# Reordering the first batch's preparation in the last stage of a two-block decoder kernel

### What is the reference?

```python
x = x + _L1_attn_ref(_layernorm(x, axis=-1), ...)                  # fast weights
x = x + _L1_xattn_ref(_layernorm(x, axis=-1), ctx_2048, ...)       # softmax attention over the context
x = x + _L1_ffn_ref(_layernorm(x, axis=-1), lut, gate_idx, up_idx, down_idx)

def _L1_xattn_ref(query, key_value, Wq, bq, Wk, bk, Wv, bv, Wo, bo):
    Q = query @ Wq.T + bq                                          # 16 heads of 16
    K = key_value @ Wk.T + bk
    V = key_value @ Wv.T + bv
    ...
    attn = jax.nn.softmax(scores, axis=-1)                         # scores = Q K^T / sqrt(16)
    ctx = jnp.einsum('bhst,bhtd->bhsd', attn, V)
    return ctx @ Wo.T + bo
```

### Which lines change?

1. At the end of the experts stage, VectorE does the last slice of the table work (`lut_work`) before the last two additions to x instead of behind them.
2. The load of the first context leaves SyncE's queue, where it stood behind nine small constants, and becomes ScalarE's first instruction in the stage. ScalarE and TensorE wait for the constants at step 15 instead of at the start of the stage.
3. GpSimd waits for the first normalized x before it clears `v_all`.
4. In `steps_alone` the key and value steps stand at other places among the query steps: from 15.5, 23.1, 28.05 on for the keys, 30.05, 36.1 and 44.1 on for the values, instead of one by one from 14 on.
5. SyncE sends the query parts, and the query stack of group 0, between the key stacks of groups 0 and 1 instead of behind both.

```diff
                 passes(body)
                 lut_work(SLICES - 2)
+                lut_work(SLICES - 1)
                 for b in range(2):
                     add_y(PASSES - 1, HALVES - 1, b)
-                lut_work(SLICES - 1)
...
-        steps_alone = sorted(range(GROUPS * STEPS), key=lambda s: s - KV_STEPS.start + 14 if s in KV_STEPS else s)
+        ALONE_KV = ((46, 15.5, 0.45), (56, 23.1, 0.9), (61, 28.05, 0.5), (65, 30.05, 0.4), (69, 36.1, 0.3), (72, 44.1, 0.05))
+
+        def place_alone(s):
+
+            if s not in KV_STEPS:
+                return s
+            first, at, apart = [piece for piece in ALONE_KV if piece[0] <= s][-1]
+            return at + (s - first) * apart
+
+        steps_alone = sorted(range(GROUPS * STEPS), key=place_alone)
...
             def _(sp):
                 for t, src in consts_list:
                     sp.dma_start(t[:], src).then_inc(const_in.sem, 16)
-                sp.dma_start(ctxT[:], d["ctxT"][0].rearrange("(k p) s -> p k s", p=P)).then_inc(ctx_in.sem, 16)
...
-                    for g in range(2):
-                        for half in range(2):
-                            stack_k(i, g, half)
+                    for half in range(2):
+                        stack_k(i, 0, half)
                     write_q(i)
                     stack_q(i, 0)
+                    for half in range(2):
+                        stack_k(i, 1, half)
                     for g in range(1, GROUPS):
                         stack_q(i, g)
...
                         if s == 7:
-
+                            pool.wait_ge(*norm_ready(i, 1))
                             pool.memset(v_all[:], 0.0).then_inc(v_set.sem, 1)
...
             def _(act):
-                act.wait_ge(const_in.sem, 16 * len(consts_list))
+                act.dma_start(ctxT[:], d["ctxT"][0].rearrange("(k p) s -> p k s", p=P)).then_inc(ctx_in.sem, 16)
...
                 def ahead(i):
                     for s in steps_alone:
+                        if s == 15:
+                            act.wait_ge(const_in.sem, 16 * len(consts_list))
                         ahead_step_at(i, s)
                     act.wait_ge(v_set.sem, 2)
...
                 pe.wait_ge(weights_in.sem, 16 * loads)
-                pe.wait_ge(const_in.sem, 16 * len(consts_list))
...
                 def ahead(i):
                     for s in steps_alone:
+                        if s == 15:
+                            pe.wait_ge(const_in.sem, 16 * len(consts_list))
                         ahead_step_at(i, s)
                     pe.wait_ge(set_.sem, 7)
```

### What did one profiled run look like?

How to read it: one execution, slowest core, us unless ns; L and a number is a source line. 1 busy time by engine, 2 the same in 40 slices (tenths; PEclk the granted TensorE clock), 3 DMA queues, 4 the chain that set the end, 5 groups by cost and what they waited for, 6 DMA issues and landing times.

```text
span 1392.9 us, 20408 instructions
## 1 busy us (share of the span) xinstructions
PE 1158.8 (83%) x7136; PEld 748.5 (54%) x7136; DVE 817.0 (59%) x1724; ACT 593.2 (43%) x1123; POOL 267.3 (19%) x245
## 2 busy tenths in 40 slices
PE   3789898876989999995748779887998879988886
PEld 2355555543868888884423435353555436543355
DVE  2745545434567777775438746775665756666622
ACT  2232423222365555552412456544643546445630
POOL 3300000002445555532500022001300013000000
PEclk9899999975999999997867999999899999998998
DMA  9010100002111111101261233322232133223000
GB/s 311 2 48 1 48 1 1 1 0 69 46 46 46 46 46 46 39 27 62 71 104 51 36 87 85 89 37 54 83 55 82 37 65 87 43 82 51 15 8 8
DMA packets 63787, 73.71 MB, mean 53 GB/s; under 512 B 12265, under 2 KB 50346, under 8 KB 63682
## 3 DMA queue, kind: packets, MB, share of 16 engines
q1 hardware_dynamic: 60962, 68.09, 19.1%
q10 hardware_dynamic: 2720, 4.26, 0.9%
HBM read 59.69 MB, written 12.46 MB: 52 GB/s over the span
## 4 chain that ended last, share of the span: by engine, by line
PE 20%; DVE 12%; issue 12%; DMA 3%; SPq 3%; ACT 1%; POOL 1%; DVEq 0%; POOLq 0%; ACTq 0%
DVE chunk_max L1960 7%; PE c_bank L2234 3%; PE c_bank L2220 3%; PE c_bank L2045 3%; PE c_bank L2196 3%; PE c_bank L2128 2%; PE c_bank L2140 2%; PE c_bank L2178 1%; SPq L1563 1%; DMA q_stack<-max_row 1%; DMA q_parts<-q_part 1%; DVE c_den L1987 1%; PE c_bank L2151 1%; SPq L1580 1%; DMA c_ctxT<-in_ctxT 1%
## 5 line engine op out<-in xcount | busy, mean ns | idle before, releaser
L1790 ACT ACTIVATE probs<-c_bank 128x512 f32<-128x512 f32 x384 | 224.3, 599 | 298.4 <-PE c_bank L2220 295.5
L1960 DVE TENSOR_REDUCE chunk_max<-c_bank 128x1 f32<-128x512 f32 (+1 forms) x512 | 264.2, 567 | 148.3 <-PE c_bank L2196 146.6
L2196 PE MATMUL c_bank<-k_stack,q_stack 96*128 96x512 bf16 (+1 forms) x512 | 173.7, 366 | 43.4 <-DVE chunk_max L1960 23.0
L2220 PE MATMUL c_bank<-q_stack,k_stack 99*128 99x256 bf16 (+1 forms) x832 | 161.1, 285 | 33.3 <-DMA q_stack<-max_row 21.8
L2220 PEld LDWEIGHTS c_bank<-q_stack,k_stack 99*128 99x128 bf16 (+1 forms) x832 | 74.3, 102 | 122.0 <-issue 39.5
L2234 PE MATMUL c_bank<-probs,c_v 128*32 128x256 f32 (+1 forms) x1664 | 119.8, 404 | 3.2 <-ACT c_den L1779 1.8
L2196 PEld LDWEIGHTS c_bank<-k_stack,q_stack 96*128 96x128 bf16 x512 | 52.1, 103 | 116.0 <-DVE chunk_max L1960 76.2
L998 PE MATMUL b_bank<-lnT_hi,w_hi 128*128 128x512 f32 x256 | 105.0, 410 | 7.4 <-DVE h_full L1232 6.7
L999 PE MATMUL b_bank<-lnT_lo,w_hi 128*128 128x512 f32 x256 | 102.8, 402 | 0.0
L1000 PE MATMUL b_bank<-lnT_hi,w_lo 128*128 128x512 f32 x256 | 102.7, 401 | 0.0
L1049 POOL TENSOR_TENSOR h_lo<-h_full,h_hi 128x512 fp32r<-128x512 f32 x64 | 85.8, 1341 | 68.3 <-ACT h_hi L1096 68.3
(11 more groups left out here) (277 smaller groups left out, 2159.8 us busy)
## 6 DMA issues: line engine op xcount, KB each, us to landing
k_stack<-k_parts SPq DMA_DIRECT2D x96, 128.0 KB, 4.3
k_parts<-k_part SPq DMA_DIRECT2D x24, 384.0 KB, 3.0
c_ctxT<-in_ctxT SPq DMA_DIRECT2D x5, 1601.0 KB, 6.8
k_stack<-k_parts SPq DMA_DIRECT2D x96, 72.1 KB, 2.6
landing<-in_gateT SPq DMA_DIRECT2D x8, 512.0 KB, 3.8
landing<-in_upT SPq DMA_DIRECT2D x8, 512.0 KB, 4.7
landing<-in_downT SPq DMA_DIRECT2D x8, 512.0 KB, 5.7
a_ctxT<-in_ctxT SPq DMA_DIRECT2D x2, 1601.0 KB, 9.8
```

Of the source, the lines that this page charges most:

```text
L1790: act.activation(probs[:, (g * PAIRS + b) % 2, t % 4].rearrange("p t s -> p (t s)"), score_bank(g, t)[:], ACT.Exp).then_inc(prob_ready.sem, 1)
L1960: dve.tensor_reduce(chunk_max[:, u % (2 * GROUP), c:c + 1], bank[MAX_BANKS[n % 3]][:, 0:width(c)], AX.X, ALU.max).then_inc(max_read.sem, 1)
L2196: pe.matmul(bank[MAX_BANKS[n % 3]][:, 0:width(c)], q_stack[0:STACK, g * GROUP + h, j * P:(j + 1) * P], k_stack[0:STACK, g % 2, h, c * CHUN ...
L2220: last = pe.matmul(score_bank(g, t)[0:m, e * SEQ:(e + 1) * SEQ], k_stack[0:DEEP, g % 2, h, tile * P:tile * P + m], q_stack[0:DEEP, g * GRO ...
```

### How fast was the old version?

| what | value |
|---|---|
| time, median of 3 | 1400.48 us (1400.17 to 1401.3) |
| the profiled execution: its time, and the span in its trace | 1394.74 us, 1392.9 us |
| TensorE matmul, busy in the span | 1158.8 us (83%) |
| VectorE, busy | 817.0 us (59%) |
| ScalarE, busy | 593.2 us (43%) |
| GpSimd, busy | 267.3 us (19%) |
| chain that ended last, share of TensorE, VectorE, issue | 20%, 12%, 12% |
| TensorE busy from 634 to 650 us of the span, and granted clock | 8.23 us, 0.75 |
| TensorE busy from 650 to 713 us, in six stretches | 0.00 of 7, 6.45 of 8, 7.04 of 9, 7.44 of 14, 9.70 of 10, 8.43 of 15 us |
| TensorE busy from 713 to 725 us, and DMA share | 0.00 us, 0.72 |

### What was predicted before the run?

Nothing runs beside the first batch's preparation, so its chain sets the time: query parts at 707.65 - 3.4 - 3.3 - 6 = 695 us, written by 698.5 instead of 720.7. Maxima move 22 us, giving 1378.5 us (1371 to 1388).

### What happened to the run time?

Run time went down by 1.5%.

The kernel after takes 1374.7 us (median, 1374.39 to 1383.57) against 1400.33 us before (1397.53 to 1401.3): a ratio of 0.9846, 95% interval 0.9816 to 0.9877. The profiled execution took 1374.81 us, with a span of 1373.0 us where before had 1392.9 us. So the medians differ by 25.6 us and the two traced executions by 19.9 us.

What follows compares the result with a forecast made beforehand.

Steps and rivals of the forecast that it cites:

- The table work: End of the experts stage: the last table slice fits before the last additions, so the last stage starts about 3.4 us earlier.
- The transposes 3.3 us sooner after the stage's start: Query chain's start: without the last-constant wait and the 3.81 us normalization, first transposes start about 3.3 us sooner.
- Six more microseconds: TensorE's queue before the query's projections: smaller value pieces and keys waiting for the context save 6 us.
- Keys written early: First batch's keys: parts written by 688 us, since the last chunk no longer waits behind late query steps.
- The query write: SyncE's queue: 12 issues ahead instead of 24; write starts near 695 us, lands in 3 to 4 us, at 698.5 us.
- The strongest way to a slower kernel: Keys between query steps hold that chain on GpSimd and ScalarE some 30 us, ending near 1408 us; slower 0.03.

### Why was the prediction right in its range and wrong in a term?

The main cause of the outcome is that nothing runs beside the first batch's preparation, and its end came earlier: from the last addition of the stage before to the issue of the first maxima row, which the attention of the first batch waits for, the kernel before needed 97.5 us and the kernel after 80.1 us, 17.4 us less. These are four amounts: 3.5 us from the table work, 3.4 us from a shorter query chain, 5.2 us that the query write no longer waits behind the key stacks, and 5.2 us from its shorter way to the first query stack (2.6 instead of 7.8 us). The forecast for the same four was 3.4, 9.3, 5.2 and 4.3 us, 22 us in all. A second trace of the kernel after, taken later, has 81.1 us in the stretch, and its median was 16.3 us below that of before on the same chip (1377.89 against 1394.23 us, interval 10 to 24 us).

Taken one at a time:

1. **The table work, predicted 3.4 us.** Right. VectorE finishes it while TensorE's last sums run; the last stage starts 0.5 us after the last addition to x instead of 4.0 us. With this move alone the stage started 0.5 us after it too.

2. **The transposes 3.3 us sooner after the stage's start.** Right: 3.8 us after it instead of 7.3. The normalization before them took 0.73 us instead of 3.81, since GpSimd now clears its tile behind it and not beside it: it took 3.81 us in all three traces where the clearing, of 3.21 us, began just before it, and 0.73 us in the five where it came behind. The Trainium skill has such a wait in "SBUF — State Buffer", section "Who interferes with whom": VectorE in its 2-port modes, which tensor_scalar can enter, and GpSimd contend for a shared pair of ports; the one that issues first holds it for the whole instruction and the other is blocked. The traces agree with 3.81 against 0.73 us; that the normalization ran in such a mode, no run here shows.

3. **Six more microseconds from keys and values that no longer stand in front of the query steps.** This is the step that failed; in sum it brought nothing. The query parts were ready 3.4 us sooner after the stage's start (54.2 instead of 57.6 us), not 9.3 (3.3 + 6). The query chain has two silu activations on its way. The gain of the start is still there at the first silu (12.2 us after the stage's start instead of 15.3). At the second it is gone (25.5 instead of 25.0): GpSimd, which works in order, waits for ScalarE's key part and does the first key subtraction before the norm of the query, for which VectorE idles 4.38 us (1.40 before), and ScalarE and TensorE work four key chunks in front of the next query steps. From there on, with fewer values in TensorE's queue, 3.8 us come back (28.8 instead of 32.6 us to the query parts). So the keys moved in where the values moved out. With only the key and value steps put back at their old places, the second silu came at 22.2 us and the query parts were ready at 54.6 us: the same end.

4. **Keys written early, by about 41 us after the predicted start of the stage.** Right: the key stacks begin at 42.1 us. With only the key and value steps back at their old places they begin at 47.8 us. This, not a shorter query chain, is what the new places bring.

5. **The query write.** Its flight was predicted as 3 to 4 us instead of 7.3, and was 2.1. Its length follows what SyncE has just issued in front of it. From the first write's issue to the first query stack it took 7.8 to 9.0 us behind 24 key-stack issues (four traces), 4.8 us right behind 12 (two), and 2.6 us where 12 issues had ended 6.7 and 7.5 us before (two).

By pieces, from the stage's start to the maxima row and against 97.2 us with only the table work moved: the queue's order alone 8.5 us; the early start alone 6.0 us (6.5 us on top of the order, 88.7 to 82.2, on one chip); start and order together 15.0 us (82.2); start and places without the order 10.4 us (86.8); all three 16.5 us (80.7). The order is the largest single piece, then the start; the places add 1.5 us where the order is there and 4.4 where it isn't (both taken between two chips, and good to about 1 us; the two traces of the kernel after alone differ by 1.1 us), because both make the same transfer wait less behind the key stacks. The table work's 3.5 us comes on top. The 97.2 us belong to a trace where the context landed after 10.49 us. In the first trace of before it landed after 8.61 us and the row went out at 93.4 us; against that, the early start alone brings 2.2 us and all three 12.8 to 13.8. So what the early start is worth depends on how late that load would have landed.

The sum was forecast as 22 us, and the stretch that the change acts on gained 17.4 us. That 1374.7 us came out, close to the 1378.5 us predicted, is in part luck: a term that was 5.9 us too large was made up for by time that the clock gave elsewhere. The two traces differ by 19.9 us: 17.4 us in this stretch, 6.4 us in front of it and -3.9 us behind it, in code that is the same. In front of it, between 275 and 300 us, TensorE was granted 0.74 of its clock in the traced execution of before and 1.00 in that of after. In six other traces, of kernels with the same code there, the stretch showed 0.73, 0.86 and 0.87 in three and 1.00 in three. In the four traces with 1.00 the last addition to x ended at 639.6 to 641.1 us, in the four others at 645.2 to 646.0 us. Behind the maxima row it is otherwise: 3.0 of the 3.9 us lie in the program's last stretch, 80.67 us at a granted clock of 0.87 instead of 77.65 us at 0.91. That was no chance of one execution. All four traces of kernels with both the table work's move and the early start took 80.5 to 80.7 us there at 0.87; the four without, among them the table work's move, the early start and the order each alone, took 77.7 to 78.2 us at 0.91. So some 3 us of the gain are lost again at the end in code that the change doesn't touch, and why the clock falls longer there is not shown. The medians differ by another 5.7 us more than the traces; the traced execution of before took 1394.74 us, 5.6 us under the median of its kernel. The clock of the other executions of before in that comparison is not known, so that part stays open. That such amounts go with the clock is seen within one kernel: four executions of the kernel after on one chip took 1384.55, 1379.79, 1375.98 and 1372.36 us at mean granted clocks of 0.925, 0.932, 0.934 and 0.939.

The strongest way to a slower kernel, keys that hold the query chain for some 30 us, happened in small: they cost it 3.6 us between the first and the second silu (13.3 instead of 9.7 us).

### What carries over to other kernels?

Where a stage's preparation runs alone, follow the one transfer that releases the next phase, and look at what its queue has issued just before it: here a small write flew 2.6 or 8.3 us depending on that alone. Steps moved out of a chain's way must go somewhere that is idle on every engine they use; moved within the same chain, what one engine gains another loses (here 3.6 us lost to keys and 3.8 us won from values). A difference of 1 to 2% between whole kernels should be split at points that both traces have before any of it is credited to the change, since unchanged stretches moved by 4 to 6 us here.

### What did the runs show of the hardware beyond expectation?

- The last constant, a small transfer, took 3.1 to 3.3 us to land in three traces with the context load issued behind it on the same queue, and 6.4 to 6.7 us in five traces where ScalarE had issued the 1601 KB context load some 4.5 us ahead of it. TensorE then idled 1.60 us for it in the kernel after. The Trainium skill, "DMA: Bandwidth & Descriptors", section "Issuing engines are not separate DMA queues", says that transfers of different issuing engines share the same DMA engines and only the issuing time is saved. The traces agree that the transfers share: the constants paid. Most of what the context won was its place ahead of nine issues, 4.5 us; it also landed 6.8 us after its issue instead of 8.6.
- The same context load, issued at the same place by SyncE, landed after 8.61 us in one trace and 10.49 and 10.69 us in two others. There the query parts were ready 3.5 us later after the stage's start (61.1 against 57.6 us) in code that is the same up to there, of which the load itself explains some 2 us. So the size of a piece is safest between traces of one chip.
- The last stretch of the program, the same code in all kernels, took 77.7 to 78.2 us at a granted clock of 0.91 in four traces and 80.5 to 80.7 us at 0.87 in the four of the kernels with both the table work's move and the early start. So a clock that differs in unchanged code can go with the kernel, and not with the single execution alone.
